# Gate, feed-forward and both norms as a stage of the recurrence, by groups of 128 columns

### What does this kernel compute?

```python
gate = sigmoid(silu(x @ Wu1 + bu1) @ Wu2 + bu2)
y = x + (y @ Wo) * gate
z = rms(y, ff_norm_w)                       # mean of squares over the 128 features
y = y + silu(z @ Wff1) * (z @ Wff3) @ Wff2  # 128 -> 512 -> 128
x = x + gate_a * y                          # then a layer norm with scale and shift
...                                         # then 6 layers of windowed attention and feed-forward
```

### What does the change do?

`gate_and_ff` goes, and its arithmetic becomes `finish(g, u)`, a stage of the recurrence for one group of 128 columns (the first of the six has 76 of its own), with 6 steps on TensorE, 5 on ScalarE and 12 on VectorE. Groups 10, 12, 14 are called `early` and 11, 13, 15 `late`, by where their steps stand in a period's list. All groups share one set of buffers (`finish_values`, `finish_squares`, ...) and two PSUM banks, so one group's stage follows another's. The loop still ends at the same last period. The lists of steps of all engines are put in another order, for all periods. Layer 0's `wqkv` and the rotary tables load while the recurrence runs, into the space of its input and its weights; the rest of layer 0's weights loads at the start of `windowed_layers`. There, the first tile waits for the tables alone. Semaphores are cleared only when their numbers are used again, and then the other engines wait for the clearing. The core of the diff (most of the reordered `run` lines are left out):

```diff
 def signals(nc, s, scope, prefix, names):
 
-    for sem in s.spent:
-        nc.gpsimd.sem_clear(sem)
     q = {n: scope.enter_context(nc.semaphore(f"{prefix}_{n}")) for n in names.split()}
-    s.spent = list(q.values())
+    again = [sem for sem in q.values() if sem.num in s.used]
+    for sem in again:
+        clear = nc.gpsimd.sem_clear(sem)
+    if again:
+        clear.then_inc(s.fresh, 1)
+        s.rounds += 1
+        for eng in (nc.sync, nc.tensor, nc.scalar, nc.vector):
+            eng.wait_ge(s.fresh, s.rounds)
+    s.used |= {sem.num for sem in q.values()}
...
-            with ExitStack() as conv:
-                s.conv = sbuf(nc, conv, "conv_out", [P, STREAM])
-                s.leaky = sbuf(nc, conv, "leaky_conv", [P, STREAM])
-                with ExitStack() as early:
-                    s.x_full = sbuf(nc, early, "x_stream", [P, STREAM])
-                    s.h_full = sbuf(nc, early, "h_stream", [P, STREAM])
-                    modulation(nc, s)
-                    norm_and_conv(nc, s)
-                recurrence(nc, s)
+            s.tables = sbuf(nc, attn, "spike_qkv_weights_then_tables", [P, 4 * H * DK])
+            s.wqkv = sbuf(nc, attn, "conv_then_layer_wqkv", [P, 2, a["wqkv"].shape[2]])
+            s.scales = sbuf(nc, attn, "layer_qk_scales", [P, 2, 4 * DH])
+            s.leaky, s.conv = (s.wqkv[:, k, 0:STREAM] for k in range(2))
+            s.spare = [s.wqkv[:, k, STREAM + 512 * n:STREAM + 512 * n + 512] for k in range(2) for n in range(2)]
+            with ExitStack() as early:
+                s.x_full = sbuf(nc, early, "x_stream", [P, STREAM])
+                s.h_full = sbuf(nc, early, "h_stream", [P, STREAM])
+                modulation(nc, s)
+                norm_and_conv(nc, s)
+            recurrence(nc, s)
             FI = a["w1"].shape[2]
-            s.wqkv = sbuf(nc, attn, "layer_wqkv", [P, 2, a["wqkv"].shape[2]])
             s.wo = sbuf(nc, attn, "layer_wo_pairs", [P, 2, PAIRS, D])
-            s.scales = sbuf(nc, attn, "layer_qk_scales", [P, 2, 4 * DH])
             s.w1 = sbuf(nc, attn, "layer_w1", [P, 2, FI])
             s.w2 = sbuf(nc, attn, "layer_w2", [P, 2, a["w2"].shape[1] // P, D])
             s.vecs = sbuf(nc, attn, "layer_vectors", [P, 2, a["vecs"].shape[2]])
-            gate_and_ff(nc, s)
             windowed_layers(nc, s, out)
...
-        w4 = sb("w4", [P, 4, H * DK])
+        w4 = s.tables[:].rearrange("p (n c) -> p n c", n=4)
...
-        sq, rk, rq, sqq, ksb, vsb, qsb = (full(n) for n in
-                                        "k_squares k_norms q_norms q_squares k_raw v_raw q_raw".split())
+        sq, sqq, ksb, qsb = s.spare
+        rk, rq, vsb = (full(n) for n in "k_norms q_norms v_raw".split())
...
+        FF = a["L0_attn_Wff1"].shape[1]
+        FK = FF // P
+        fy, fsq, fz = (sb("finish_" + n, [P, GROUP]) for n in "values squares normed".split())
+        fact, fup = (sb("finish_" + n, [P, FK, GROUP]) for n in "act up".split())
+        assert FK == 4
...
+        PAIR = (NG - OUT0) // 2
+        FIN0 = NG - PAIR + 1
+        own_columns = lambda g: (max(FIRST, GROUP * outs(g)), GROUP * outs(g) + GROUP)
...
+                sp.wait_ge(q["drive_mm"], NG)
+                sp.wait_ge(q["k_sums"], NG)
+                sp.wait_ge(q["q_sums"], NG - OUT0)
+                load_attention(sp, s, 0)
+                sp.wait_ge(q["q_mm"], NG - OUT0)
+                sp.wait_ge(q["k_mm"], NG)
+                sp.wait_ge(q["v_mm"], NG)
+                sp.dma_start(s.tables[:, 0:REGION // TILE * 4 * DH], a["tabs"].rearrange("p t d -> p (t d)")).then_inc(s.tables_in, 16)
...
             @block.tensor
...
+                def finish(g, u):
+
+                    f = outs(g)
+                    lo, hi = own_columns(g)
+                    n = hi - lo
+                    first, second = ps[:, CHAIN, :], ps[:, LINKS, :]
+                    if u == 0:
+                        pe.wait_ge(q["fin_squared"], f + 1)
+                        pe.wait_ge(q["al_in"], NG)
+                        if f:
+                            pe.wait_ge(q["fin_rstd"], f)
+                        pe.matmul(first[:, 0:n], s.ones[:], fsq[:, 0:n], start=True, stop=True).then_inc(q["fin_sums"], 1)
+                    elif u in (1, 2):
+                        m = u - 1
+                        if m == 0:
+                            pe.wait_ge(q["fin_z"], f + 1)
+                        else:
+                            pe.wait_ge(q["kept"], 8 * NG)
+                            pe.wait_ge(q["resets"], 2 * HB * NG)
+                            if f:
+                                pe.wait_ge(q["fin_centered"], f)
+                        for k in range(FK):
+                            ins = pe.matmul((first, second)[m][:, GROUP * k:GROUP * k + n], s.wff[:, m, P * k:P * k + P],
+                                            fz[:, 0:n], start=True, stop=True)
+                        ins.then_inc(q["fin_ff"], 1)
+                    elif u == 3:
+                        pe.wait_ge(q["fin_ready"], f + 1)
+                        for k in range(FK):
+                            ins = pe.matmul(first[:, 0:n], s.wff2[:, k, :], fup[:, k, 0:n], start=(k == 0), stop=(k == FK - 1))
+                        ins.then_inc(q["fin_ff2"], 1)
+                    elif u == 4:
+                        pe.wait_ge(q["fin_x"], f + 1)
+                        pe.matmul(second[:, 0:n], s.ones[:], s.x[:, lo:hi], start=True, stop=True).then_inc(q["fin_x_sums"], 1)
+                    elif u == 5:
+                        pe.wait_ge(q["fin_squared2"], f + 1)
+                        pe.matmul(first[:, 0:n], s.ones[:], fsq[:, 0:n], start=True, stop=True).then_inc(q["fin_sums2"], 1)
+
+                def early(e, u):
+                    if e < PAIR:
+                        finish(OUT0 + 2 * e, u)
+
+                def late(e, u):
+                    if e < PAIR:
+                        finish(OUT0 + 2 * e + 1, u)
+
...
-                    run(elements, p + 1, 2)
-                    run(state, p - 2, 30)
-                    run(output, p - 2, 0)
+                    run(fronts, p + 1, 31)
+                    run(output, p - 2, 1)
                     run(matrices, p, 0)
                     run(state, p - 1, 0)
-                    run(output, p - 2, 1)
+                    run(elements, p + 1, 2)
                     run(matrices, p, 1)
...
...
                     run(output, p - 2, 20)
+                    run(state, p - 1, 18)
+                    run(matrices, p, 14)
+                    run(early, p - FIN0 - 1, 0)
                     run(fronts, p + 2, 16)
-                    run(state, p - 1, 18)
+                    run(fronts, p + 2, 17)
                     run(output, p - 2, 21)
-                    run(matrices, p, 10)
+                    run(state, p - 1, 20)
+                    run(matrices, p, 15)
+                    run(early, p - FIN0 - 1, 1)
                     run(fronts, p + 2, 23)
                     run(fronts, p + 2, 24)
-                    run(fronts, p + 2, 17)
-                    run(state, p - 1, 20)
-                    run(fronts, p + 2, 26)
-                    run(matrices, p, 14)
-                    run(matrices, p, 33)
-                    run(fronts, p + 2, 28)
+                    run(early, p - FIN0 - 1, 2)
                     run(state, p - 1, 22)
-                    run(fronts, p + 2, 29)
-                    run(matrices, p, 34)
-                    run(matrices, p, 15)
-                    run(fronts, p + 2, 27)
-                    run(fronts, p + 2, 30)
...
             @block.scalar
...
+                def finish(g, u):
+
+                    f = outs(g)
+                    lo, hi = own_columns(g)
+                    n = hi - lo
+                    of = fsq[:, 0:n]
+                    if u == 0:
+                        act.wait_ge(q["fin_in"], f + 1)
+                        if f:
+                            act.wait_ge(q["fin_scaled"], 2 * f - 1)
+                        act.activation(of, fy[:, 0:n], ACT.Square).then_inc(q["fin_squared"], 1)
+                    elif u == 1:
+                        act.wait_ge(q["fin_sums"], f + 1)
+                        own(act.activation(of, ps[:, CHAIN, 0:n], ACT.Ln, scale=1.0 / D, bias=1e-6))
+                        act.activation(of, of, ACT.Exp, scale=-0.5).then_inc(q["fin_rms"], 1)
+                    elif u == 2:
+                        act.wait_ge(q["fin_pre"], f + 1)
+                        sigmoid_of = fact[:, :, 0:n]
+                        own(act.activation(sigmoid_of, sigmoid_of, ACT.Exp, scale=-1.0))
+                        own(act.activation(sigmoid_of, sigmoid_of, ACT.Ln, bias=1.0))
+                        act.activation(sigmoid_of, sigmoid_of, ACT.Exp, scale=-1.0).then_inc(q["fin_sig"], 1)
+                    elif u == 3:
+                        act.wait_ge(q["fin_centered"], f + 1)
```

(194 more changed lines are left out.)

346 lines of the change are left out of this document (125 added, 221 removed).

### What did one profiled run look like?

How to read it: one execution, slowest core, us unless ns; L and a number is a source line. 1 busy time by engine, 2 the same in 40 slices (tenths; PEclk the granted TensorE clock), 3 DMA queues, 4 the chain that set the end, 5 groups by cost and what they waited for, 6 DMA issues and landing times. The chain is left out here.

```text
span 1588.0 us, 54268 instructions; the slowest of 8 cores (1575.2 to 1588.0 us)
## 1 busy us (share of the span) xinstructions
PE 1225.5 (77%) x22822; PEld 904.1 (57%) x22822; DVE 1256.9 (79%) x3092; ACT 874.0 (55%) x1774; POOL 697.0 (44%) x678
## 2 busy tenths in 40 slices
PE   4145888988888889888745788888788887888875
PEld 2034666666666667666422565656466665666553
DVE  4578898989898988742246999998899999999971
ACT  4245555555575656642122566666566666666662
POOL 0325666667676766661002444443333334333320
PEclk9566787777797889987575899999999989999996
DMA  2200000000000000000203000210210030210000
GB/s 52 59 1 1 4 4 4 4 4 4 4 4 4 4 4 4 4 4 4 71 0 100 25 28 28 92 34 27 78 48 28 15 98 28 86 39 28 15 28 20
DMA packets 23364, 43.18 MB, mean 27 GB/s; under 512 B 4849, under 2 KB 15537, under 8 KB 22354
## 3 DMA queue, kind: packets, MB, share of 16 engines
q1 hardware_dynamic: 23122, 39.71, 8.5%
HBM read 22.27 MB, written 0.26 MB: 14 GB/s over the span
## 5 line engine op out<-in xcount | busy, mean ns | idle before, releaser
L2004 PE MATMUL ps<-layer_wqkv,xs 128*128 128x512 f32 x392 | 194.9, 621 | 21.7 <-POOL xs L1963 12.0
L1451 DVE TENSOR_TENSOR_SCAN ps<-small_consts,ps 128x64 f32<-128x64 f32 x512 | 150.0, 293 | 22.9 <-DVE rc_resets L1405 0.9
L538 POOL TENSOR_TENSOR rc_state_decayed<-rc_state,rc_p 128x256 f32<-128x256 f32 x128 | 91.4, 714 | 94.8 <-DVE rc_state L1466 93.5
L2054 PE MATMUL ps<-kt,qt 128*64 128x64 f32 x2048 | 86.8, 248 | 56.1 <-ACT kt L2176 56.1
L1988 POOL TENSOR_TENSOR pr<-pr,rs 128x1024 f32<-128x1024 f32 x32 | 60.9, 1902 | 148.8 <-DVE rs L2330 148.8
L1961 POOL COPY xs<-xa 64x160 f32<-64x160 f32 x33 | 10.2, 309 | 261.7 <-PE ps L2004 195.0
L1438 DVE TENSOR_TENSOR ps<-rc_thresholds,ps 128x60 f32<-128x60 f32 x512 | 112.9, 221 | 10.5
L2054 PEld LDWEIGHTS ps<-kt,qt 128*64 128x64 f32 x2048 | 78.5, 160 | 72.1 <-issue 72.1
L2004 PEld LDWEIGHTS ps<-layer_wqkv,xs 128*128 128x128 f32 x392 | 70.3, 197 | 79.5 <-issue 77.2
L2198 ACT ACTIVATE pt<-ps 64x512 f32<-64x512 f32 x128 | 75.7, 591 | 66.6 <-PE ps L2066 64.7
L2150 ACT ACTIVATE squares<-ps 128x1024 f32<-128x1024 f32 x65 | 66.3, 1020 | 44.8 <-PE ps L2004 44.7
(11 more groups left out here) (320 smaller groups left out, 3597.6 us busy)
## 6 DMA issues: line engine op xcount, KB each, us to landing
vs<-vs SPq DMA_DIRECT2D x33, 384.0 KB, 3.5
layer_wqkv<-in_wqkv SPq DMA_DIRECT2D x6, 1536.0 KB, 8.7
vs<-vs SPq DMA_DIRECT2D x32, 128.0 KB, 3.4
layer_wo_pairs<-in_wo SPq DMA_DIRECT2D x6, 512.0 KB, 8.8
layer_w<-in_w SPq DMA_DIRECT2D x6, 341.0 KB, 7.3
layer_w<-in_w SPq DMA_DIRECT2D x6, 192.0 KB, 6.1
x_stream<-in_x SPq DMA_DIRECT2D x4, 256.0 KB, 7.9
gate_wff<-in_L_attn_Wff SPq DMA_DIRECT2D x3, 256.0 KB, 3.6
```

The costliest lines, as they stand in the source:

```text
L538: return pool.tensor_tensor(out, x, y, ALU.mult)
L1451: dve.tensor_tensor_scan(links[:, to:to + SCAN], s.ratios, links[:, link(k):link(k) + SCAN], 0.0, ALU.mult, ALU.add).then_inc(q["resets"], 1)
L2004: ins = pe.matmul(ps[:, bank0 + m, :], xs[:, j % 2, HALO:HALO + TILE], wqkv[:, l % 2, col + 512 * m:col + 512 * m + 512], start=True, stop ...
L2054: ins = pe.matmul(ps[HALF[k], S0 + f, 64 * m:64 * m + 64], qt[:, m, n, :], kt[:, m, WIN * n:WIN * n + 2 * WIN], start=True, stop=True)
```

### How long did it take before?

| what | us |
|---|---|
| time, median of 3 runs | 1591.89 (1590.04 to 1594.09) |
| the profiled execution's own time | 1589.84 |
| its span on the slowest core (core 0) | 1588.0 |
| spans of the 8 cores | 1575.2 to 1588.0 |
| busy in the span: TensorE | 1225.5 (77%) |
| busy: VectorE | 1256.9 (79%) |
| busy: ScalarE | 874.0 (55%) |
| busy: GpSimd | 697.0 (44%) |

### Did it help?

The kernel now needs 1.8% more time.

The changed kernel takes 1620.41 us (median; 1617.91 to 1626.57) where the kernel before, in the same comparison, takes 1592.99 us: 1.0184 times as long, 95% interval 1.0144 to 1.0225. It is slower by about 28 us, and the forecast was a gain of 20. (A few executions of single kernels, up to 1678 us, had the cores of one or both dies disturbed; ratios leave them out.)

What follows compares the result with a forecast made beforehand. The prediction took a chain of waits, with no engine full, to set the time where the change acts. A gain of 27 us behind the recurrence less 9 us in its last groups, net 18 to 20, gave 1572 us, range 1556 to 1588.

Steps and rivals of the forecast that it cites:

- The reordered lists of the other periods: Recurrence periods outside the last groups: the new order of the engines' steps was counted as costing nothing.
- The strongest way to the other side: Steady periods: the new order lengthens some twenty by 1.5 us each, 30 us, giving about 1602 us; chance of slower 0.07.
- The tail: Last recurrence output to first windowed matmul: that matmul starts at 816 instead of 843.2 us, a gain of 27 us.
- The end of group 14's finishing: Behind the recurrence: group 14, mostly finished behind group 15's output, ends at 797 us.
- One group's finishing: Behind the recurrence: one group's serial passes, matmuls and hand-overs take about 13.5 us; group 15 ends at 811 us.
- the way into the windowed layers: After group 15's finishing: clearing of semaphores and the first tile's preparation take 5 us more.
- the wait for the masks' transfer: Between gate stage and first windowed matmul: a load wait of 6.96 us on the path, which the change takes out.
- The last groups: Last state chains: finishing groups 10 to 12 there holds state steps up, 3 us for each, 9 us.
- group 13 is finished: End of the recurrence: group 13's finishing is done during group 15's output.

### Why was the prediction wrong?

The prediction was 1572 us, from 27 us gained behind the recurrence less 9 us lost in its last groups. The time went from 1593 to 1620 us, because the new order of the steps lengthens every group of the recurrence.

**The step that failed: "The reordered lists of the other periods I count as nothing."** This is the main cause. With the new lists alone in the kernel before, and nothing else changed, it took 1.0281 times as long, about 45 us (33 to 57 by the interval); a steady group took 39.1 us instead of 36.7. With the old lists put back into the changed kernel a group took 36.9. In five steady groups VectorE's same passes took 177.95 us instead of 165.82, nearly the whole of the stretch's 13.2 us. The profile of before could have warned: VectorE was busy for 165.82 of 184.30 us there, so whatever lengthens its passes lengthens the recurrence.

**What lengthens them.** In the new order, VectorE's passes with two inputs in SBUF fall under GpSimd's passes and stand until those end: the same reset pass takes 0.27 us alone and 1.26 us behind GpSimd's 1.27 us pass, once in every group. When most of GpSimd's wide passes were cut to one column, the two orders, 45 us apart, came within some 4 us. Counted against the fastest tenth of each shape, VectorE's passes stand 22.7 us longer than free ones in five groups of the changed kernel and 11.8 us in the kernel before, every time beside a pass of GpSimd. Not all of the difference is of this kind: with GpSimd's new list alone in the kernel before, a group grew by 0.9 us while VectorE's busy time grew by 0.3 us (1.3 in five groups), and the state passes waited 5.1 us in five groups for GpSimd's results. TensorE's lower clock (0.768 for 0.815 in these groups) may hold 0.4 to 0.7 of the 2.8 us that a group lost, by an estimate from the groups of both kernels.

**The strongest way to the other side** was named as this one, with 30 us and 1602 us, and it named the right engine, as the one with least room. But it gave no mechanism, used the share over the whole span (79%) where the steady groups have 90%, and left only 7 chances in 100 for a slower kernel. The rows that the argument used, averages and the tail's timeline, say nothing of what happens when two lists are shifted against each other. A rewrite of every engine's list in a stretch that holds over a third of the time (171 to 768 us of 1588 on core 0) was the largest unknown of the change, and was priced at nothing.

**The tail: the gain came, for another sum than the forecast's.** From the last output of the recurrence to the first matmul of the windowed layers 36 us were forecast instead of 63.2, a gain of 27. Measured are 38.8 instead of 63.3 us (median of the cores), a gain of 24.5. That it came so near is partly luck, as the terms miss on both sides. The end of group 14's finishing, put 17 us behind the last output, stands 11.5 us behind it. One group's finishing, estimated at 13.5 us, takes 15.6 (842.51 to 858.14). And the way into the windowed layers, estimated at 5 us, takes 11.6 (858.14 to 869.77): 4.2 us pass first, 3.6 of them while GpSimd clears 51 semaphores that all engines now wait for, and then the first matmul waits for VectorE's filling of five buffers with zeros, up to 869.71. The forecast took the wait for the masks' transfer as time to be saved; in the kernel before, the filling with zeros ran beside it and ended at the same moment (841.36 and 841.37 us), so that taking away the load alone could bring at most the 1.8 us from there to the first matmul (843.20). That way, 9.7 us before, has become 2 us longer.

**The last groups: the right order of size, in part in other places.** 9 us were taken for finishing groups 10 to 12 among the last state steps. Against the kernel before with the new lists alone, the changed kernel loses 4.3 us in groups 13 to 15, beside which these steps run. It loses another 4.3 us between the last state pass and the last output (17.0 us for 12.7), where group 13 is finished, which the forecast counted as free; this is why the stretch behind the last state pass gained 20.2 us and not 24.5. TensorE's granted clock beside the finishing steps was 0.93 on core 0, where the kernel before has 0.65 in its last 48 us of state steps. That may be why they cost so little; no run separates it.

**A term that the forecast put at nothing: the loads.** 2.4 MB of loads moved into the recurrence, and in the group beside which they run, group 12, the changed kernel is 4.3 us longer than the kernel before with the new lists alone, before any finishing step runs. With the old lists put back into the changed kernel it is 4.4 us longer than the kernel before. On every core of the changed kernel TensorE stands still there for 4.0 to 6.3 us with no wait that the profile shows, until just after the weights have landed. Why isn't shown, and no run moved the loads.

**The stage by itself.** Against the kernel before with the new lists alone, the changed kernel gains 20.7 us from the last state pass on and loses 8.6 us in groups 12 to 15. So in the new lists the stage with its loads brings some 12 us, and by the ratios 1.0281 and 1.0184, each against the kernel before, some 15; their intervals just touch. Woven into the old lists it brings nothing (ratio 1.0005): what it gains at the end it loses in groups 12 to 15. It was not what made the kernel slow.

### What carries over to other kernels?

When a change rewrites the order of the work in a stretch whose busiest engine is at 90%, price that rewrite first, and test it alone; 20 us saved in the tail don't pay for some 3 us in each of 12 groups. Where VectorE and GpSimd work side by side, compare the mean time of the same VectorE pass between two orders: standing behind a GpSimd pass doesn't show as idle time, it hides in the busy time of VectorE's pass. When a load is taken off the path between two blocks, look for what it had been covering (zeroing of buffers, clearing of semaphores), and move that too. When a load is moved into a busy stretch, look there for idle time without a wait.

### What did the runs show of the hardware?

A VectorE pass of 128x64 with two inputs in SBUF took 0.27 us alone, and 1.26 and 1.36 us when it began 0.08 and 0.06 us behind a GpSimd pass of 1.27 and 1.28 us; it ended within 0.15 us of GpSimd's end. Clearing 51 semaphores one by one on GpSimd kept all engines for most of the 4.3 us that VectorE's first instruction waited, about 0.07 us each by the spacing of the clears in the trace. A pass with one input in SBUF was held up too: `rc_ex<-rc_al`, 0.22 us at its shortest, took 1.22 us in the kernel before when it began 0.14 us behind a GpSimd pass of 1.27 us. Cutting most of GpSimd's wide passes to one column, which nearly halves its busy time (126 to 72 us in five groups), took 9.8 us off VectorE's busy time in five groups of the old order (165.82 to 156.05) and 1.4 us off a group. TensorE stood still for 3.3 to 6.3 us, with no wait shown, on all cores of the two kernels that load 2.4 MB during the recurrence, and never longer than 2.8 us in the same stretch of four kernels that don't.
